# Values of the last chunks made in the expert stage, input normalised in place, first queries and keys loaded before the attention, last softmax sums split

## The edit

In the first stage x is loaded straight into the tile of all normalised rows and normalised in place, with all eight loads issued at once; PE and DVE start on the identity, scale and bias alone. ACT writes the latents straight into `cT`, which the kernel before filled by a DMA. The values of chunks 0 to 4 are stored in halves; those of chunks 5 to 7 (24 products of 512 columns) move to the first 24 steps of the second stage, with their stores. The gate and up weights (8 MB) are loaded in the first stage, and the cosine and sine tables (2 MB) at the start of the second. Rows for the experts have four buffers for two. At step 48 the first queries and the first keys of the attention are loaded from memory into tiles that live over both stages. In the last group DVE adds up the second half of the exponentials, and POOL the first half and then DVE's sum. The diff is cut to its core.

```diff
+V_EARLY = 5
...
-        x_in = [m.sb(f"x_in{u}", [P, CT, D]) for u in range(2)]
...
-        c_c = [m.sb(f"c_c{u}", [P, 2, CH]) for u in range(2)]
-        v_c = [m.sb(f"v_c{u}", [P, H, CT, DH]) for u in range(2)]
+        v_half = [m.sb(f"v_half{n}", [P, H // 2, CT, DH]) for n in range(2)]
...
-                need(sp, norm1, CT * (n - 1))
-                sp.dma_start(x_in[n % 2][:, :, :], x_t[n]).then_inc(x_loaded[n % 2], 16)
+                sp.dma_start(xn_all[:, tiles(n), :], x_t[n]).then_inc(x_loaded[n], 16)
 
             load(0)
+            sp.dma_start(ident[:, :], identity).then_inc(ident_in, 16)
+            sp.dma_start(scale_sb[:, :], ln_scale).then_inc(ident_in, 16)
+            sp.dma_start(bias_sb[:, :], ln_bias).then_inc(ident_in, 16)
             load(1)
-            sp.dma_start(ident[:, :], identity).then_inc(weights_in, 16)
-            sp.dma_start(scale_sb[:, :], ln_scale).then_inc(weights_in, 16)
-            sp.dma_start(bias_sb[:, :], ln_bias).then_inc(weights_in, 16)
             sp.dma_start(wdq_sb[:, :, :], wdq.rearrange("(k p) c -> p k c", p=P)).then_inc(weights_in, 16)
             sp.dma_start(wdkv_sb[:, :, :], wdkv.rearrange("(k p) c -> p k c", p=P)).then_inc(weights_in, 16)
+            sp.dma_start(router_sb[:, :, :], router.rearrange("(k p) e -> p k e", p=P)).then_inc(weights_in, 16)
             sp.dma_start(wuv_sb[:, :], wuv).then_inc(weights_in, 16)
-            sp.dma_start(router_sb[:, :, :], router.rearrange("(k p) e -> p k e", p=P)).then_inc(weights_in, 16)
             sp.dma_start(iota_sb[:, :], iota).then_inc(weights_in, 16)
             sp.dma_start(earlier_sb[:, :], earlier).then_inc(weights_in, 16)
+            for n in range(2, chunks):
+                load(n)
...
-                if within(n + 2, chunks):
-                    load(n + 2)
                 sp.wait_ge(latent_out, 2 * (n + 1))
-                sp.dma_start(cT[:, :, CH * n:CH * (n + 1)], c_c[n % 2][:, :, :]).then_inc(kept_v[n % 2], 16)
-                sp.wait_ge(v_out, VN * (n + 1))
-                sp.dma_start(v_scratch[n], v_c[n % 2][:, :, :, :]).then_inc(kept_v[n % 2], 16)
-
+                experts = slice(E // chunks * n, E // chunks * (n + 1))
+                sp.dma_start(gu_sb[:, experts, :, :], w_gu[:, experts, :, :]).then_inc(ahead_in, 16)
+                if n < V_EARLY:
+                    for half in range(2):
+                        sp.wait_ge(v_out, VN * n + CT * (half + 1))
+                        sp.dma_start(v_scratch[n][:, H // 2 * half:H // 2 * (half + 1), :, :], v_half[half][:, :, :, :]).then_inc(kept_v[half], 16)
+
+            sp.dma_start(qk_first[:, :, :], w_qk[0]).then_inc(ahead_in, 16)
             for n in range(chunks):
...
-                    dve.wait_ge(x_loaded[u], 16 * (n // 2 + 1))
-                    norm(n, 0, x_in[u], xn, moments1[:, tiles(n), :], rstd1[:, tiles(n)], norm1)
+                    dve.wait_ge(x_loaded[n], 16)
+                    norm(n, 0, xn, xn, moments1[:, tiles(n), :], rstd1[:, tiles(n)], norm1)
...
-                        dve.wait_ge(weights_in, 16 * 9)
+                        dve.wait_ge(ident_in, 48)
...
-                    need(act, kept_v[v], 32 * ((n - 1) // 2))
-                    need(act, v_done, VN * (n - 2))
                     for k in range(2):
                         act.wait_ge(latent, 2 * (n - 1) + 1 + k)
-                        nc.scalar.activation(c_c[v][:, k, :], c_bank[k][:, :], ACT.Copy).then_inc(latent_out, 1)
+                        nc.scalar.activation(cT[:, k, CH * (n - 1):CH * n], c_bank[k][:, :], ACT.Copy).then_inc(latent_out, 1)
...
-                if within(n - 1, chunks):
-                    for j in range(CT):
-                        for half in range(2):
-                            act.wait_ge(v_done, VN * (n - 1) + 2 * j + half + 1)
-                            nc.scalar.activation(v_c[v][:, H // 2 * half:H // 2 * (half + 1), j, :],
-                                                 v_bank[half][:, :].rearrange("p (h d) -> p h d", d=DH), ACT.Copy).then_inc(v_out, 1)
+                if within(n - 1, V_EARLY):
+                    for half in range(2):
+                        need(act, kept_v[half], 16 * (n - 1))
+                        for j in range(CT):
+                            act.wait_ge(v_done, VN * (n - 1) + CT * half + j + 1)
+                            nc.scalar.activation(v_half[half][:, :, j, :], v_bank[j % 2][:, :].rearrange("p (h d) -> p h d", d=DH), ACT.Copy
+                                                 ).then_inc(v_out, 1)
...
-            pe.wait_ge(weights_in, 16 * 9)
+            pe.wait_ge(ident_in, 48)
...
-                    for j in range(CT):
-                        for half in range(2):
-                            need(pe, v_out, VN * (n - 1) + 2 * (j - 1) + half + 1)
-                            nc.tensor.matmul(v_bank[half][:, :], c_c[v][:, 1, j * P:(j + 1) * P],
+                if within(n - 1, V_EARLY):
+                    for half in range(2):
+                        for j in range(CT):
+                            need(pe, v_out, VN * (n - 1) + CT * half + j - 1)
+                            nc.tensor.matmul(v_bank[j % 2][:, :], cT[:, 1, CH * (n - 1) + j * P:CH * (n - 1) + (j + 1) * P],
...
+    EARLY_AT = FIRST + 16
+    AHEAD = 4
+    V_LATE = (TOKENS // CH - V_EARLY) * 2 * CT
...
+        rows = [upto[u // 2][:, :, :].rearrange("p t e -> p (t e)")[:, D * (u % 2):D * (u % 2 + 1)] for u in range(AHEAD)]
...
+        def v_unit(n):
+
+            return V_EARLY + n // (2 * CT), n // CT % 2, n % CT
...
+            sp.dma_start(cos_sb[:, :], cos_t).then_inc(tables_in, 16)
+            sp.dma_start(sin_sb[:, :], sin_t).then_inc(tables_in, 16)
...
-                need(sp, xt_done, f - 1)
-                sp.dma_start(rows[f % 2][:, :], slot_rows.rearrange("(t p) d -> t p d", p=P)[f]).then_inc(rows_in[f % 2], 16)
+                need(sp, xt_done, f - AHEAD + 1)
+                sp.dma_start(rows[f % AHEAD][:, :], slot_rows.rearrange("(t p) d -> t p d", p=P)[f]).then_inc(rows_in[f % AHEAD], 16)
...
-                    load_rows(0)
-                    load_rows(1)
+                    for n in range(AHEAD):
+                        load_rows(n)
...
-                if f is not None and 0 < f < SLOT_TILES - 1:
-                    load_rows(f + 1)
+                if f is not None and 0 < f <= SLOT_TILES - AHEAD:
+                    load_rows(f + AHEAD - 1)
...
+                if 0 < s <= V_LATE and s % 2 == 0:
+                    tile, half, j = v_unit(s - 2)
+                    sp.wait_ge(v_out, s)
+                    sp.dma_start(v_scratch[tile][:, H // 2 * half:H // 2 * (half + 1), j:j + 2, :], v_late[j // 2][:, :, :, :]).then_inc(v_kept[j // 2], 16)
+                if s == EARLY_AT:
+                    for u in range(DEEP):
+                        sp.wait_ge(stored[u], 32 * (8 // DEEP))
+                    for u in range(2):
+                        sp.wait_ge(v_kept[u], 16 * (V_LATE // CT))
+                    for to, rows_of in QUARTERS:
+                        sp.dma_start(q_first[to, :, :].bitcast(F32), qk_scratch[0][rows_of, 0:2, 0:CH]).then_inc(q_early, 16)
+                    for to, rows_of in QUARTERS:
+                        sp.dma_start(k_first[to, :, :].bitcast(F32), qk_scratch[0][rows_of, 2:4, :]).then_inc(k_early, 16)
...
+                if s < V_LATE:
+                    tile, half, j = v_unit(s)
+                    need(pe, v_out, s - 1)
+                    nc.tensor.matmul(gu_bank[s % 2][:, :], cT[:, 1, CH * tile + P * j:CH * tile + P * (j + 1)],
+                                     wuv_sb[:, half * CH:(half + 1) * CH], start=True, stop=True).then_inc(v_done, 1)
...
-                if s < E:
-                    act.dma_start(gu_sb[:, s:s + 1, :, :], w_gu[:, s:s + 1, :, :]).then_inc(experts_in, 16)
...
+                if s < V_LATE:
+                    tile, half, j = v_unit(s)
+                    act.wait_ge(v_done, s + 1)
+                    need(act, v_kept[j // 2], 16 * (s // CT))
+                    nc.scalar.activation(v_late[j // 2][:, :, j % 2, :], gu_bank[s % 2][:, :].rearrange("p (h d) -> p h d", d=DH), ACT.Copy).then_inc(v_out, 1)
...
+            dve.wait_ge(tables_in, 32)
...
-        q_hl = m.sb("q_hl", [P, 2, S], F32R)
-        k_hl = [m.sb(f"k_hl{w}", [P, 2, S], F32R) for w in range(2)]
+        q_hl = [q_first] + [m.sb(f"q_hl{n}", [P, 2, CH], F32R) for n in range(1, QC)]
+        k_hl = [k_first, m.sb("k_second", [P, 2, S], F32R)]
...
+        half_sum = m.sb("half_sum", [P, 2, CH])
...
+        q_in = [q_early] + [m.sem(f"q_in{n}") for n in range(1, QC)]
+        k_in = [k_early, m.sem("k_in1")]
...
+        def final(g):
+
+            return isinstance(g, int) and g == GROUPS - 1
...
-            load_q(0, 0)
-            load_k(0, 0)
...
+                if isinstance(g, int) and g == GROUPS:
+                    pe.wait_ge(add_done, ADDS * (g - 1) + HALF)
```

(103 more changed lines are left out.)

24 lines of the change are left out of this document (14 added, 10 removed).

## What the kernel has to compute

```python
xn = layernorm(x)
h = layernorm(xn) * ln_scale + ln_bias
c_q, c_kv = h @ w_down_q.T, h @ w_down_kv.T
q, k = rope(c_q @ w_up_q.T), rope(c_kv @ w_up_k.T)      # per head
v = c_kv @ w_up_v.T
attn = softmax(q @ k.T / 8) @ v
x + (attn @ w_out.T + xn) + sum over the two best experts of
    softmax(top2(xn @ router_w)) * ((silu(gate) * up) @ w_down)    # gate, up = xn @ w_gate_up
```

## Baseline

| what | value |
|---|---|
| median of 3 runs | 2996.0 us (2994.0 to 2997.47) |
| the profiled execution, its own time | 2998.85 us |
| its span | 2997.0 us |
| PE, DVE, ACT, POOL busy | 95%, 78%, 49%, 79% of the span |
| first stage | 0 to 174.9 us |
| placing the tokens (DVE) | 174.96 to 187.4 us |
| first 32 steps of projections | 187.4 to about 292 us |
| experts with the other 96 steps | to about 638 us |
| attention | the rest |
| 220 to 240 us | PE busy 12.04 of 20 us at clock 0.50, DMA 408 GB/s |
| load of acc (4 MB) | issued at 655.7 us, landed 21.9 us later |

### One profiled run, no edit

One profiled execution on the slowest core, in us unless ns is written; L12 is line 12 of the kernel. 1 busy time (PEld: TensorE's weight loads), 2 busy tenths in 40 slices (PEclk: granted clock), 3 DMA queues, 4 the chain that ended last, 5 costly groups with the idle time before them and its releaser, 6 DMA issues.

```text
span 2997.0 us, 51241 instructions
## 1 busy us (share of the span) xinstructions
PE 2846.2 (95%) x17540; PEld 1573.7 (53%) x17540; DVE 2339.2 (78%) x2653; ACT 1471.4 (49%) x1844; POOL 2372.1 (79%) x1145
## 2 busy tenths in 40 slices
PE   6956999959999999999999999999999999999998
PEld 3412555535555555555555555555555555555554
DVE  5568777757888888788888887888888888888884
ACT  2435777736444444444444444444444444444443
POOL 1135333318999999999999998999999999999997
PEclk8965999979999999999999999999999999999999
DMA  5669666672021211202020202020202020212100
GB/s 225 232 257 342 209 217 212 215 233 56 18 63 29 54 47 34 62 22 60 27 55 27 62 19 65 19 62 19 64 19 69 19 64 19 62 29 54 47 11 24
DMA packets 133665, 256.38 MB, mean 86 GB/s; under 512 B 17145, under 2 KB 71289, under 8 KB 128770
## 3 DMA queue, kind: packets, MB, share of 16 engines
q1 hardware_dynamic: 123778, 217.09, 23.7%
q0 software_dynamic: 6144, 16.79, 1.8%
q10 hardware_dynamic: 3456, 18.88, 1.6%
HBM read 131.05 MB, written 117.44 MB: 83 GB/s over the span
## 4 chain that ended last, share of the span: by engine, by line
PE 75%; ACT 1%; DVE 1%; issue 1%; POOL 1%; DMA 0%; SPq 0%; POOLq 0%; ACTq 0%
PE s_bank L932 29%; PE s_bank L913 24%; PE a_bank L897 8%; PE s_bank L919 8%; PE s_bank L965 4%; PE s_bank L940 2%; DVE maxes L1026 1%; POOL sums L1143 1%; ACT acc L1007 1%; PE s_bank L953 0%; ACT probs L1001 0%; DMA k_hl<-qk_scratch 0%; DVE acc L1096 0%; POOLq L730 0%; SPq L822 0%
## 5 line engine op out<-in xcount | busy, mean ns | idle before, releaser
L1143 POOL TENSOR_TENSOR sums<-sums,probs 128x1024 f32<-128x1024 f32 x704 | 1783.4, 2533 | 66.6
L1026 DVE TENSOR_REDUCE maxes<-a_bank 128x2 f32<-128x1024 f32 x1024 | 1200.8, 1225 | 161.8 <-PE a_bank L897 160.3
L1001 ACT ACTIVATE probs<-s_bank 128x1024 f32<-128x1024 f32 x1024 | 1049.6, 1026 | 240.1 <-PE s_bank L919 132.2
L932 PE MATMUL s_bank<-probs,v_sb 128*64 128x512 f32 x4096 | 925.2, 594 | 0.3 <-ACT probs L1001 0.3
L913 PE MATMUL s_bank<-q_hl,k_hl 64*128 64x512 f32 x6144 | 901.3, 398 | 13.1 <-ACT probs L1001 11.6
L913 PEld LDWEIGHTS s_bank<-q_hl,k_hl 64*128 64x128 f32 x6144 | 515.5, 185 | 237.5 <-ACT probs L1001 172.2
L932 PEld LDWEIGHTS s_bank<-probs,v_sb 128*64 128x64 f32 x4096 | 286.4, 137 | 508.7 <-issue 478.3
L1011 ACT ACTIVATE o_raw<-s_bank 128x512 f32<-128x512 f32 x64 | 38.3, 598 | 1000.2 <-PE s_bank L932 1000.2
L897 PE MATMUL a_bank<-k_hl,q_hl 64*128 64x512 f32 x2048 | 417.7, 404 | 26.7 <-DMA k_hl<-qk_scratch 19.3
L919 PE MATMUL s_bank<-row_max,ones_row 64*128 64x512 f32 x2048 | 404.0, 390 | 0.0
L715 POOL TENSOR_TENSOR by_sin<-turned,sin_sb 128x512 f32<-128x512 f32 x96 | 122.1, 1272 | 233.7 <-ACT turned L595 233.7
(11 more groups left out here) (117 smaller groups left out, 2116.2 us busy)
## 6 DMA issues: line engine op xcount, KB each, us to landing
qk_scratch<-hi SPq DMA_DIRECT2D x128, 256.0 KB, 2.1
qk_scratch<-lo SPq DMA_DIRECT2D x128, 256.0 KB, 2.1
q_hl<-qk_scratch SPq DMA_DIRECT2D x256, 128.0 KB, 2.7
k_hl<-qk_scratch SPq DMA_DIRECT2D x64, 512.0 KB, 8.8
v_scratch<-v_c SPq DMA_DIRECT2D x8, 2048.0 KB, 7.4
v_sb<-v_scratch SPq DMA_DIRECT2D x64, 256.0 KB, 11.2
slot_rows<-zeros ACTq DMA_DIRECT2D x8, 1280.0 KB, 8.3
rows<-slot_rows SPq DMA_DIRECT2D x80, 128.0 KB, 2.4
```

Source lines behind the costliest of these rows:

```text
L932: mm = nc.tensor.matmul(own(c, 0)[DH * u:DH * (u + 1), 0, :], v_sb[w][:, u, s, :], probs[:, 2 * s + u, :], start=(s == 0), stop=(s == KT - 1))
L1001: nc.scalar.activation(probs[:, 2 * s:2 * s + 2, :], own(c, s)[:, :, :], ACT.Exp, scale=SCALE).then_inc(exp_done, 1)
L1026: nc.vector.tensor_reduce(maxes[:, :, s // 4, s % 4:s % 4 + 1], a_bank[s % 2][:, :, :], AX.X, ALU.max).then_inc(max_done, 1)
L1143: nc.gpsimd.tensor_tensor(total[:, :, :], probs[:, 0:2, :] if n == 1 else total[:, :, :], term, ALU.add).then_inc(add_done, 1)
```

## Measured

Change in run time: -1.7%.

The changed kernel takes 2945.5 us (median; 2944.26 to 2946.35) beside 2996.7 us for the kernel before on the same chip: the ratio is 0.983 (1.7% less), with a 95% interval of 0.9813 to 0.9847. The profiled executions have spans of 2944.5 and 2997.0 us.

A forecast was written before the change was run, and what follows sets the result against it. The attention loop was taken as PE bound and left alone, the first stage as PE bound at roughly 18 us a chunk. 33 - 5 + 9 + 16 + 4 = 57 us; 2996 - 57 = 2939, said as 2940 us, range 2915 to 2965.

The forecast's parts named there:

- first stage: Stage before the second stage: x loaded early, a start waiting for fewer weights and values moved out together save 33 us.
- expert tiles: Expert tiles: PE waited 17.4 us for rows; with four buffers about 9 us comes back.
- the wait for x: First stage: DVE waited 23.1 us for x; loading x early gives back 10 us.
- an earlier start: Beginning of the first stage: waiting for fewer weights saves 5 us.
- The late values: First stage: values of the last three chunks leave; 10 us for two, and a barrier about 10 us sooner.
- First 32 projections: Second stage, about 187 to 292 us: 24 new value products, at half clock 2.08 us each, lose 5 us.
- Start of the attention: Start of attention: PE waited 19.3 us for first keys; keys already there and acc landing earlier bring back 16 us.
- Tail: End of kernel: five fewer POOL additions, against a DVE chain that first inverts, save 4 us.
- The other side: First 24 second-stage steps: product, eviction and store in series cost 64 us, kernel 3003 us; called unlikely, slower 0.03.

## Looking back

### Why the prediction was right

The forecast was 2940 us (2915 to 2965) and faster; measured were 2945.5 us for 2996.7. The direction, the range and the main place of the gain held. The sum was 57 us, and 51 came by the medians (52.5 by the spans). That it came so close is in part luck: three of its five terms were off by 7 to 8 us each, the first stage giving 8 more and the expert tiles 8 less than forecast, and these two cancel. Within the first stage two more errors offset each other in part.

**Main cause.** The first stage ends 41.0 us sooner (134.0 us for 175.0), which is most of the 52.5 us between the spans. Two things make it up. With all values made in the first stage again, it ended at 144.9 us: leaving three chunks of values to the next stage is worth 10.9 us by that profile (9.0 against the slowest of four profiles with the same first stage, 134.0 to 136.0). The other 30 us are mostly an even pace: between the latents of one chunk and the next pass 14.2 us in four of the seven gaps (the others are 18.7, 7.5 and 22.9 us), and before the change four of the seven were 20 to 30 us.

**Where the uneven pace came from.** The prediction took the stage for bound by PE at roughly 18 us a chunk, and put 10 us on the wait for x and 5 us on an earlier start. The 18 us were an average over gaps of 14 and of 20 to 30. The start gave nothing (first latents at 20.2 us for 20.4); the pace gave 23 us up to the sixth chunk alone. That x was issued late is not enough to explain it: with x loaded as late as before, the stage still ended at 135.6 us. With late x and 2 MB of weights issued just ahead of x for chunk 3, where the tables were before, x landed 14.9 us after its issue, DVE waited 9.4 us, and the stage ended at 147.1 us; with the same 2 MB and x loaded at the start, at 132.1 us. So 11 to 15 of the 30 us are shown to be a late load of x behind a large transfer in the same queue (11.5 between the two runs with late x, 15.0 between the two with the 2 MB moved up, one profile each), a thing that the change removes twice over, by loading x first and by moving the tables away. Part of that price is clock: from 60 to 80 us the granted clock of TensorE was 0.57 before and 0.69 with late x behind the 2 MB, and 1.00 in the three runs in which DVE waited less than 0.5 us for x behind the start. The Trainium skill, "DMA: Bandwidth & Descriptors", section "Queues, rings and completion order", says that on each DMA engine the descriptors of a ring are consumed in ring order; these landing times agree, 14.9 us behind 2 MB for a median of 6.0 in that run.

The other 15 to 19 us are not isolated. Gap by gap, against the run with all values in the first stage, the fourth chunk's gap was 15.6 us longer before, of which late x behind the 2 MB brought back 12; the sixth chunk's gap was 5.9 us longer, the second's 3.3, the last's 2.3, and the last 3 lie from the last latents on. Before, DVE waited 4.0 and 2.6 us for x of two more chunks, issued right behind a 2 MB store of values, and latents were copied by a DMA in the same queue. Neither was tried by itself.

**The late values gave the first stage half of what was forecast:** about 20 us (10 for the products of two chunks, 10 for what follows the last latents), for 9 to 11. Behind the last latents the gain came (5.6 us to the next stage, for 14.9 with all values early). In the loop it did not, 106.0 us from the first latents to the last for 108.1. Without value products to make, PE caught up with DVE in the last chunk and waited 1.40 and 3.53 us for normalised rows; from 112 to 120 us the granted clock was 0.50, and 16 router products took 3.44 us where they took 1.85 with all values early. The last chunk, after the change and then with all values early:

```profile
110.98 1.97 PE L380 MATMUL t_bank<-ident,xn 128*128 128x128 f32 x8 [3.53 <-DVE xn L242]
112.74 3.44 PE L347 MATMUL c_bank<-router_sb,xnT_c 128*128 128x16 f32 x16
...
120.74 1.85 PE L347 MATMUL c_bank<-router_sb,xnT_c 128*128 128x16 f32 x16
```

**First 32 projections: 5 us lost were forecast, 11.8 were measured** (107.2 us for 95.4; 9.0 to 11.8 over the five profiles with this code). The step that was off was to weigh the late values against DMA volume and engine time alone. With the values back in the first stage the stretch took 88.2 us: what else had changed there, above all 8 MB of gate and up weights less, is worth 7 us, and the late values cost 16 to 19. Of these, 3 to 6 us are a queue effect that the sum did not have: a store of late values stood behind 2 MB of down weights and landed 13.2 us after its issue, ACT stopped 10.9 us for its buffer, and since values, rotated projections and their low parts pass through ACT in one order, everything stopped. With the down weights six steps later the stretch took 101.1 us. With stores in runs of 4 KB for 512 bytes it took 102.6 us, though the stop stayed. The Trainium skill, "DMA: Bandwidth & Descriptors", section "Specifications", gives 512 bytes as the least transfer for line rate; single stores of both kinds did land alike (median 3.9 us), and whether long runs shorten the stretch at all is open. The remaining 13 us of the late values are not taken apart: with the down weights later ACT was busy for 66.7 us of the stretch, for 55.8 with all values early, and still waited 11.1 us for stores of late values. The move as a whole is a loss: 9 to 11 us gained, 16 to 19 lost; with all values early the attention started at 598.9 us for 608.0.

**Expert tiles: 9 us were forecast, 1.1 came.** PE's wait for rows fell from 17.4 us to 1.5 with four row buffers, and with the early load of keys taken out the tiles took 326.0 us for 338.9 before the change. I read these 12.9 us as the worth of the buffers; two buffers were not tried alone. The early load took 10 to 12 of them back. The prediction counted that load as free; its 2.5 MB went ahead of the small store of expert results, ACT waited 10.3 us for the buffer, and PE stood behind ACT.

**Start of the attention: 16 us forecast, 16.4 measured.** The mechanism was right, keys there at the start. Set against what the load costs at step 48, the early load is worth about 4 us of the 16: without it the tiles took 11.8 us less and the start 15.7 more, the attention started at 611.1 us for 608.0, and the kernel took 2952.8 us (ratio to before 0.9851, for 0.983; the intervals overlap).

**Tail: 4 us forecast, about 3 measured, and not in every execution.** The prediction counted 21.6 us from an exponential that is not the last; three more follow it, and from the end of the last one it was 18.3. From the end of the last one to the end of the span pass 26.9 us, for 30.1 before. Before, PE waited 2.64 us there for POOL's sums; after the change POOL was done first, and PE's last values and products were what was left. But of the eight profiled executions with this tail only four ran so (25.6 to 27.1 us). In the other four PE waited 5.3 to 6.1 us for POOL, and 33.5 to 34.3 us passed: POOL reached the last group later, and DVE's last four additions, which then ran beside POOL's, took 11.8 to 12.6 us for 5.2. Here with x loaded late:

```profile
2916.09 11.83 DVE L1135 TENSOR_TENSOR half_sum<-half_sum,probs 128x1024 f32<-128x1024 f32 x4
...
2932.65 1.97 PE L992 MATMUL s_bank<-sums,ones_sum 128*64 128x512 f32 x4 [5.28 <-POOL sums L1212]
```

The attention took 2332.0 to 2336.5 us in the first four and 2338.7 to 2342.3 in the others (before the change 2342.3): splitting the sums took POOL off the chain only in half of the executions.

**The other side**, 24 steps with product, eviction and store one after the other, 64 us, did not happen: the values cost 16 to 19 us. They overlapped with the projections, and the granted clock of the stretch was 0.79, for 0.50 before.

### What to carry to other kernels

A transfer that is moved to where an engine has time still takes a place in a queue: ask which small store or load is issued right behind it, and how many steps of buffering that one has. Here 2 to 2.5 MB stopped an engine 9 to 11 us in three places (x, late values, expert results); issue what others wait for first, and large transfers away from tight buffers. Work that is moved off one stage has to be priced in the stage that takes it, by a run with that move alone undone. And an engine that is relieved may only come to wait for the next one: here 24 value products less made the chunk loop only 2 us shorter, for waits on DVE and a lower granted clock.

### What the runs showed of the hardware

DVE's addition of two SBUF tiles of 128x1024 took 1.30 us when POOL stood still (5.21 us for four) and 3.27 us while POOL added tiles of the same size (6.54 us for two). With x loaded late, the same four additions took 11.83 us beside POOL's. A split of the sums between the two engines is worth less while both run. In the last group of the changed kernel (start, us):

```profile
2904.18 17.41 POOL L1211 TENSOR_TENSOR sums<-sums,probs 128x1024 f32<-128x1024 f32 x6
...
2912.83 6.54 DVE L1134 TENSOR_TENSOR half_sum<-half_sum,probs 128x1024 f32<-128x1024 f32 x2
...
2921.94 5.21 DVE L1134 TENSOR_TENSOR half_sum<-half_sum,probs 128x1024 f32<-128x1024 f32 x4
...
2927.22 2.37 POOL L1211 TENSOR_TENSOR sums<-sums,half_sum 128x1024 f32<-128x1024 f32 x1 [5.64 <-DVE half_sum L1134]
```

An issue on SP can itself take long: one issue of a 256 KB store took 6.65 us, where the median is 0.34 us. It stood 4.4 us behind the 2 MB of down weights, among stores of late values in runs of 512 bytes. All five profiled executions with both have such an issue (5.5 to 6.7 us); with the weights six steps later, with runs of 4 KB, or with no late values, the longest issue of such a store took 1.1 us.

```profile
215.50 6.65 SPq L532 DMA_DIRECT2D qk_scratch<-hi  x1
```
